# Attention inside a recurrent kernel: scores, mask and exponentials on 64, 128, 192 or 256 keys instead of 128 or 256

## The diff under test

The limit `L` now goes in steps of 64 keys: 64 in blocks 1 to 8, 128 in 9 to 16, 192 in 17 to 24 and 256 from 25 on. Score product, mask, row maximum and exponential work on `L` columns; the mask product covers the last 64 of them instead of the last 128. The products that turn the weights and mix the values keep tiles of 128 by 128, so the unused part of `pr` is set to zero once at the start. The code of a block is now written out in eleven bodies besides the first instead of eight (loops count as one body each).

```diff
+QUARTER = NBLK // 4
+G = T // 4
...
         def side_by_side(s, L, Lp):
-            return L == T and not (Lp == P and s == 0)
+            return L > P and not (Lp <= P and s == 0)
...
         def schedule(eng, iteration):
             iteration(0, True, 0, 0, None)
-            iteration(1, True, P, 0, None)
-            with eng.Fori(2, HALF + 1) as i:
+            iteration(1, True, G, 0, None)
+            with eng.Fori(2, QUARTER + 1) as i:
+                iteration(i, True, G, G, -2)
+            iteration(QUARTER + 1, True, P, G, -2)
+            with eng.Fori(QUARTER + 2, HALF + 1) as i:
                 iteration(i, True, P, P, -2)
-            iteration(HALF + 1, True, T, P, None)
-            with eng.Fori(HALF + 2, 3 * E + 3) as i:
-                iteration(i, True, T, T, -3)
+            iteration(HALF + 1, True, P + G, P, None)
+            with eng.Fori(HALF + 2, HALF + QUARTER + 1) as i:
+                iteration(i, True, P + G, P + G, -3)
+            iteration(HALF + QUARTER + 1, True, T, P + G, -3)
+            iteration(HALF + QUARTER + 2, True, T, T, -3)
             with eng.Fori(3 * E + 3, NBLK) as i:
                 iteration(i, True, T, T, None)
...
+        def blocks(L):
+            return -(-L // P)
...
             g.memset(kT[:], 0.0).then_inc(init, 1)
+            g.memset(pr[:], 0.0).then_inc(init, 1)
...
             def turned(v, s, n, L):
-                p, w = n % 2, 64 * (L // P) + P
+                p, w = n % 2, 64 * blocks(L) + P
...
             def score(v, s, n, L):
...
                 mm(bank[:, 0:L], qb[:, n % 4].rearrange("p h q -> p (h q)"), kT[:, h, b, 0:L], start=True, stop=False,
                    skip_group_check=True)
-                mm(bank[:, L - P:L], identb[:], maskb[:, L - P:L], start=False, stop=True,
+                mm(bank[:, L - G:L], identb[:], maskb[:, L - G:L], start=False, stop=True,
                    skip_group_check=True).then_inc(s_mm, 1)
...
             def turn(v, s, n, L):
-                for c in range(L // P):
+                for c in range(blocks(L)):
                     mm(bA[:, c * 64:(c + 1) * 64], pr[:, n % 2, c * P:(c + 1) * P], Cm[:, n % 2], start=True,
                        stop=True)
-                o = 64 * (L // P)
-                nc.tensor.transpose(bA[:, o:o + P], vT[:, h, b, L - P:L], ident).then_inc(at_mm, 1)
+                o, keys = 64 * blocks(L), P * blocks(L)
+                nc.tensor.transpose(bA[:, o:o + P], vT[:, h, b, keys - P:keys], ident).then_inc(at_mm, 1)
```

More of the change, by code:

```diff
@@ L394, in schedule @@
             iteration(NBLK + 1, False, 0, T, None)
-        assert HALF - 1 + 3 * E + 1 - HALF == 3 * E
+        assert HALF - 1 + 3 * E + 1 - HALF == 3 * E and HALF + QUARTER + 3 == 3 * E + 3
+        def blocks(L):
+            return -(-L // P)
         def g_at(c):
@@ L431, in _ @@
             g.memset(gtab[:, T:], 0.0).then_inc(init, 1)
-            pool.wait_ge(init, 14)
+            pool.wait_ge(init, 15)
             g.memset(d0z[:, :, 0:1], 0.0).then_inc(init, 1)
@@ L584, in _ @@
             act.reg_load(half_inv, RINV[0:1, :].bitcast(U32))
-            act.wait_ge(init, 16)
+            act.wait_ge(init, 17)
             inv = act.alloc_register("inv")
@@ L665, in iteration @@
                         round_weights(v, s, w)
-                    if L == T and Lp == P and 3 <= s < 3 + B:
+                    if L > P and 0 < Lp <= P and 3 <= s < 3 + B:
                         act.wait_ge(v0_mm, s - 2)
@@ L807, in _ @@
             v.tensor_copy(bt[:, :, :, 2], bn32[:]).then_inc(whp_rdy, 1)
-            dve.wait_ge(init, 16)
+            dve.wait_ge(init, 17)
             hl = h32[:, 1, :, 2].rearrange("p (k b) -> p k b", k=KC)
@@ L963, in iteration @@
                 v = counter(i)
-                late = L == T or (L == 0 and Lp == T)
+                late = L > P or (L == 0 and Lp > P)
                 for s in range(U):
@@ L969, in iteration @@
                     un = unit(s, L_T, L, Lp)
-                    if un and late and not (s == 0 and Lp == P):
+                    if un and late and not (s == 0 and Lp <= P):
                         join(v, s - 1, *un)
@@ L1202, in _ @@
             pe.wait_ge(whp_rdy, KC + 7)
-            pe.wait_ge(init, 16)
+            pe.wait_ge(init, 17)
             for bank in (bR, bZ):
@@ L1324, in turn @@
                     pe.wait_ge(v_rdy, v(0))
-                for c in range(L // P):
+                for c in range(blocks(L)):
                     mm(bA[:, c * 64:(c + 1) * 64], pr[:, n % 2, c * P:(c + 1) * P], Cm[:, n % 2], start=True,
                        stop=True)
-                o = 64 * (L // P)
-                nc.tensor.transpose(bA[:, o:o + P], vT[:, h, b, L - P:L], ident).then_inc(at_mm, 1)
+                o, keys = 64 * blocks(L), P * blocks(L)
+                nc.tensor.transpose(bA[:, o:o + P], vT[:, h, b, keys - P:keys], ident).then_inc(at_mm, 1)
             def mix(v, s, n, L):
                 b, h = at_unit(n)
-                w = 64 * (L // P)
+                w = 64 * blocks(L)
                 pe.wait_ge(at_cp, v(s - L_O - 7))
@@ L1337, in mix @@
                     mm(bO[:, 0:64], v0[:, b, h, :], As[:, n % 2, 0:64], start=True, stop=False)
-                mm(bO[:, 0:64], As[:, n % 2, w:w + P], As[:, n % 2, w - 64:w], start=(L == P),
+                mm(bO[:, 0:64], As[:, n % 2, w:w + P], As[:, n % 2, w - 64:w], start=(L <= P),
                    stop=True).then_inc(o_mm, 1)
@@ L1375, in iteration @@
                         step(v, s, 32, side_by_side(s, L, Lp))
-                        if L < T:
-                            reset_in(v, s + 1, L == T, side_by_side(s, L, Lp))
+                        if L <= P:
+                            reset_in(v, s + 1, L > P, side_by_side(s, L, Lp))
                     if isinstance(i, int) and i == 0:
@@ L1388, in iteration @@
                         variance(s - 3)
-                    if s == 0 and L == T:
+                    if s == 0 and L > P:
                         if w is not None:
@@ L1392, in iteration @@
                         else:
-                            pe.wait_ge(w_cp, U * (HALF - 1 if Lp == P else 3 * E))
+                            pe.wait_ge(w_cp, U * (HALF - 1 if Lp <= P else 3 * E))
                     if s == 0 and L:
@@ L1397, in iteration @@
                         project(v, range(3, 6))
-                    if L == T and Lp == P:
+                    if L > P and 0 < Lp <= P:
                         if s == 3:
@@ L1410, in iteration @@
                         update_in(v, s + 1)
-                        if L == T:
-                            reset_in(v, s + 1, L == T, side_by_side(s, L, Lp))
+                        if L > P:
+                            reset_in(v, s + 1, L > P, side_by_side(s, L, Lp))
                         candidate_in(v, s + 1)
```

## The program it belongs to

```python
# a GRU over the 256 tokens of x gives the attention its input, step by step
def cell(h, x):
    gi = x @ W_ih + b_ih
    gh = h @ W_hh + b_hh
    i_r, i_z, i_n = jnp.split(gi, 3, axis=-1)
    h_r, h_z, h_n = jnp.split(gh, 3, axis=-1)
    r = jax.nn.sigmoid(i_r + h_r)
    z = jax.nn.sigmoid(i_z + h_z)
    n = jnp.tanh(i_n + r * h_n)
    h_new = (1.0 - z) * n + z * h
    return (h_new, h_new)
...
# differential attention: 16 heads, each two score maps of head size 8
def causal_attn(q, k, v):
    scale = d ** (-0.5)
    scores = jnp.einsum('bqhd,bkhd->bhqk', q, k) * scale
    mask = jnp.tril(jnp.ones((s, s), dtype=bool))
    scores = jnp.where(mask[None, None], scores, jnp.finfo(scores.dtype).min)
    p = jax.nn.softmax(scores, axis=-1)
    return jnp.einsum('bhqk,bkhe->bqhe', p, v)
...
attn = rms_norm(attn1 - lam * attn2, ln_w, ln_b) * (1.0 - LAMBDA_INIT)
x = x + attn.reshape(b, s, D) @ Wo      # x is (4, 256, 256)
# then pooling over blocks, a layer norm and eight quantized experts
```

## Where the time went without the edit

| what | value |
|---|---|
| time, median of 3 runs | 838.96 us |
| the profiled execution's own time | 842.43 us |
| its span | 840.4 us |
| busy PE / VectorE / ScalarE / GpSimd | 741.0 / 687.3 / 473.3 / 278.3 us |
| PE busy in 150 to 200 us (128 keys) | 46.91 of 50 us |
| VectorE busy in 150 to 200 us | 44.28 of 50 us |
| PE busy in 500 to 550 us (256 keys) | 49.60 of 50 us |
| VectorE busy in 500 to 550 us | 44.54 of 50 us |
| granted TensorE clock in both stretches | 1.00 |

### Its profile

The page is one execution under the profiler, slowest core; times in us unless marked ns, Lnnn a source line. Parts: engine busy times, 40 slices in busy tenths (PEclk is TensorE's granted clock), DMA queues, the critical chain, the costliest instruction groups (busy, mean ns, idle before and its releaser), DMA issues.

```text
span 840.4 us, 38036 instructions
## 1 busy us (share of the span) xinstructions
PE 741.0 (88%) x12926; PEld 647.6 (77%) x12926; DVE 687.3 (82%) x3700; ACT 473.3 (56%) x1792; POOL 278.3 (33%) x692
## 2 busy tenths in 40 slices
PE   4466899999999999999999999999999998737985
PEld 2134899998899999998999999999999986515343
DVE  3845788888888888888988888888999977647695
ACT  2544366666666666666666666666565555115311
POOL 2330333334333333344333333333333341012440
PEclk9877599999999999999999999999999998655899
DMA  7100000000000000000000000000000000000000
GB/s 254 28 1 2 3 15 12 12 12 12 12 25 12 12 12 12 12 12 15 3 16 23 12 12 12 12 12 0 3 0 0 0 0 2 0 0 1 1 19 32
DMA packets 13185, 13.54 MB, mean 16 GB/s; under 512 B 2300, under 2 KB 12376, under 8 KB 13144
## 3 DMA queue, kind: packets, MB, share of 16 engines
q1 hardware_dynamic: 13144, 13.01, 5.0%
HBM read 11.96 MB, written 1.05 MB: 15 GB/s over the span
## 4 chain that ended last, share of the span: by engine, by line
PE 62%; DVE 21%; ACT 7%; issue 5%; POOL 2%; SPq 1%; DMA 1%; DVEq 0%; POOLq 0%; ACTq 0%
PE bank_A L1326 8%; PE bank_M L1313 6%; PE bank_S L1313 5%; PE bank_Z L1257 4%; PE bank_R L1275 4%; PE bank_O L1338 4%; PE bank_N L1285 4%; PE bank_P L1299 4%; PE bank_R L1257 3%; PE bank_A L1329 3%; PE bank_O L1337 2%; PE bank_R L1224 2%; DVE hp L860 2%; DVE nsum L860 2%; DVE ar_x L1008 2%
## 5 line engine op out<-in xcount | busy, mean ns | idle before, releaser
L500 POOL TENSOR_TENSOR qb<-qT,cf 128x128 f32<-128x128 f32 x256 | 120.0, 475 | 123.2 <-DVE hp L891 90.7
L1326 PE MATMUL bank_A<-Cm,pr 128*128 128x64 f32 x768 | 128.8, 277 | 0.5 <-ACT As L614 0.3
L1326 PEld LDWEIGHTS bank_A<-Cm,pr 128*128 128x128 f32 x768 | 106.8, 193 | 18.0 <-DVE Cm L930 1.2
L614 ACT COPY As<-bank_A 128x192 f32<-128x192 f32 (+1 forms) x256 | 88.1, 344 | 37.5 <-PE bank_A L1329 35.8
L1257 PE MATMUL bank_Z<-hp,whp 128*128 128x32 f16 x2048 | 93.1, 184 | 0.0
L1338 PE MATMUL bank_O<-As 128*128 128x64 f32 x512 | 92.7, 263 | 0.0
L1275 PE MATMUL bank_R<-hp,whp 128*128 128x32 f16 x2192 | 84.5, 182 | 8.5 <-DVE hp L891 6.0
L1285 PE MATMUL bank_N<-hp,whp 128*128 128x16 f16 x2048 | 89.4, 173 | 0.0
L598 ACT ACTIVATE tz<-zsum 128x8 f32<-128x8 f32 x256 | 53.8, 210 | 45.4 <-DVE zsum L860 45.4
L1338 PEld LDWEIGHTS bank_O<-As 128*128 128x128 f32 x512 | 78.9, 194 | 0.4 <-issue 0.2
L1313 PE MATMUL bank_S<-ar_k,qb 128*128 128x128 f32 (+1 forms) x256 | 74.4, 373 | 5.0 <-POOL qb L500 4.9
(11 more groups left out here) (348 smaller groups left out, 2180.6 us busy)
## 6 DMA issues: line engine op xcount, KB each, us to landing
ar_att<-in_L_ffn_wg SPq DMA_DIRECT2D x8, 256.0 KB, 2.6
ar_att<-in_L_ffn_wu SPq DMA_DIRECT2D x8, 256.0 KB, 2.7
ar_att<-in_L_ffn_wd SPq DMA_DIRECT2D x8, 256.0 KB, 2.7
xtb<-in_x SPq DMA_DIRECT2D x4, 256.0 KB, 5.0
out<-ar_v SPq DMA_DIRECT2D x32, 32.0 KB, 1.8
ar_whh<-in_L_cond_W_hh SPq DMA_DIRECT2D x1, 768.0 KB, 4.5
ar_wih<-in_L_cond_W_ih SPq DMA_DIRECT2D x1, 768.0 KB, 6.2
cf<-in_consts SPq DMA_DIRECT2D x1, 571.0 KB, 4.8
```

The source lines that it names most:

```text
L500: g.tensor_tensor(qb[:, n % 4], qT[:, h, :, b].unsqueeze(1).broadcast_to([P, SM, U]), C["qmask"].unsqueeze(2).broadcast_to([P, SM, U]), AL ...
L614: a.copy(As[:, p, 0:w], bA[:, 0:w]).then_inc(at_cp, 1)
L1326: mm(bA[:, c * 64:(c + 1) * 64], pr[:, n % 2, c * P:(c + 1) * P], Cm[:, n % 2], start=True, stop=True)
```

## Measured

Run time went up by 0.98%.

The changed kernel takes 846.30 us (median of 15 runs, 842.11 to 851.37) against 837.96 us (15 runs, 835.68 to 842.48): ratio 1.0098, 95% interval 1.0075 to 1.0122. It is slower by about 8 us. The profiled executions span 845.8 and 840.4 us.

What follows compares the result with a forecast made beforehand. The prediction took TensorE to bound blocks with 256 keys, and TensorE or the recurrence's VectorE and ScalarE loop, by step, those with 128. It summed 6 + 3 + 1 - 1 = 9 us off and forecast 830 us, 823.5 to 836.5.

Steps and rivals of the forecast that it cites:

- Which engine bounds the stage of 64 keys: Blocks 1 to 8: TensorE bounds only some two steps of eight, the recurrence's loop through VectorE and ScalarE the others.
- Blocks 1 to 8: 3 us off: 128 to 64 keys: score 0.08 us shorter, maximum about 75 ns, exponential about 65; 0.05 us per unit, 3 us.
- Blocks 17 to 24: 6 us off: 256 to 192 keys: TensorE could give 8.5 us, but the recurrence's loop shrinks less; 0.09 us per unit, 6 us.
- The half mask product in the other blocks: 1 us off: Blocks 9 to 16 and 25 to 32: at most 0.03 us a unit, 1 us for all 128 units.
- Late code of the extra bodies: 1 us back, or 846 us in the worst case: Three more bodies cost 1 us; at worst, late code costs some 3 us at each of four edges, ending at 846 us.

Runs made afterwards that it cites:

- another pair (837.96 and 835.49 us): Changed kernel without its 64-key stage (blocks 1 to 16 at 128 keys): 837.96 us; that kernel with mask product whole again in blocks 1 to 16: 835.49 us.

## Looking back

### Why the prediction was wrong

The prediction said 830 us, 8 us faster; the kernel became 8.3 us slower (846.30 against 837.96 us, ratio 1.0098, 1.0075 to 1.0122).

**The main cause** is TensorE's clock in blocks 1 to 8. With the score product cut to 64 columns TensorE has less to do between two steps of the recurrence, and the granted clock no longer stays at full speed (2.4 GHz): in blocks 2 to 8 it falls to 0.50 (1.2 GHz) seven times, for 6.8 to 10.2 us each. Blocks 1 to 8 have a mean clock of 0.78 instead of 0.94, that is 73 us at the lower level instead of 18 (2 x (1 - 0.78) x 164.95 and 2 x (1 - 0.94) x 151.46), and take 164.95 instead of 151.46 us. With the score product alone put back to 128 columns there, blocks 1 to 8 took 153.14 us and the kernel 838.41 us. With the score product alone narrowed in the kernel before, the kernel went from 837.17 to 843.36 us and the median clock of its runs from 0.933 to 0.913. Less work on the engine made the kernel slower, and more work made it faster. The five profiles of kernels with 128 score columns there have no new fall in blocks 2 to 8 or one, the two with 64 columns have five and seven.

The busy times of the two kernels are not far apart. Between two of the falls (171.10 to 184.50 us) the engine was busy for 12.38 of 13.40 us, 92%; in a block of the stage of 128 keys, where the clock stayed, it was busy for 17.78 of 18.80 us, 95%.

The page "TensorE: Matmul & The Clock Gate" of the Trainium skill says in "What's actually happening" that "the default state is throttled, and activity releases the throttle", with 1.2 and 2.4 GHz as the two levels; the trace agrees, with 0.50 and 1.00 and nothing between them but averages. In "A second HAM failure mode: psum-queue depth-cycling" it tells of a kernel, with wider products than these, in which small idle times between groups of matmuls let the clock swing between the two levels; blocks 2 to 8, with TensorE idle for 1.02 of the 13.40 us ahead of a fall and seven falls, agree with that.

Step by step:

- *Which engine bounds the stage of 64 keys.* It said that TensorE sets only some two steps of eight there and the recurrence's loop through VectorE and ScalarE the others. That was right in kind and low in number. In one block of the kernel before, the chain is on TensorE alone for three whole steps (from product to product into `bank_R` 2.41, 2.40 and 2.22 us) and leaves it in the others:

```profile
161.37 0.41 PE bank_R L1275 x16
163.78 0.41 PE bank_R L1275 x16
166.18 0.41 PE bank_R L1275 x16
...
167.03 0.25 DVE nsum L860
...
169.21 0.18 DVE nsum L860
...
177.92 0.42 PE bank_R L1275 x16
180.14 0.42 PE bank_R L1275 x16
```

- *The step that failed* is what followed. The prediction took TensorE's work in the shadow of the loop as free to take away, and had no term for the clock: it let the 1.00 that the profile showed in the kernel before stand for the kernel after. It didn't stand, as that work held the clock.
- *Blocks 1 to 8: 3 us off.* It counted 0.05 us per unit for a score product shorter by 0.08 us in some steps, a maximum shorter by 75 ns and an exponential shorter by 65. The score product lost 0.05 us. The other two got shorter by 67 and 55 ns and gave nothing that shows: with both narrow and all products of blocks 1 to 16 whole, the kernel took 836.04 us, and with neither 835.49 us, and its blocks at full clock took 18.74 us, against 18.77 in the kernel before. Instead of 3 us off, the stage cost 13.5 us.
- *Blocks 17 to 24: 6 us off.* The sign was right and the term twice too large: the profile gives 2.9 us, and with this stage as the only narrowing (and the half mask from there on) the kernel took 835.49 against 838.18 us (0.9965, 0.9936 to 0.9995). That is 0.045 us per unit where the prediction counted 0.09. Of the 0.13 us that it took TensorE to lose, 0.10 were there: from score to the end of the turning product its list went from 1.02 us (0.51, 0.06 and 0.45) to 0.92 us (0.42, 0.03 and 0.47), as the turning product grew. (0.105 and 0.03 us for 64 units are 8.6 us, not the 8.5 written; nothing hangs on it.) And TensorE stopped being the only bound: for some steps the chain of the kernel after runs through the loop of VectorE, at 2.21 us from one new state (`hp` L903) to the next, which narrower products don't shorten:

```profile
500.07 0.10 DVE hp L903
...
500.39 0.36 DVE nmx L929
500.75 0.17 DVE rsum L872
...
501.27 0.25 DVE nsum L872
...
501.86 0.20 DVE hp L872
502.06 0.11 DVE h L872
...
502.28 0.12 DVE hp L903
...
513.22 0.42 PE bank_S L1325 x2
513.67 0.47 PE bank_A L1338 x4
514.14 0.12 PE bank_A L1341
```

- *The half mask product in the other blocks: 1 us off.* Nearly nothing: blocks of 128 keys take 18.78 us before and after, and blocks 25 to 31 together 0.5 us less. In blocks of 128 keys the 0.03 us came back at once, as the turning product behind the mask took 0.25 instead of 0.22 us.
- *Late code of the extra bodies: 1 us back, or 846 us in the worst case.* The time met that worst case's number by luck, and not by its way: no run shows a cost of 3 us at an edge. The bodies were miscounted besides: there are four more (twelve instead of eight), not three. Kernels with the same twelve bodies but wide score products in blocks 1 to 8 took 836.04 and 838.41 us, and the blocks in which a new body starts show no jump: block 9 takes 18.91 us (18.81 before), block 18 20.14 us (20.02).

The whole run comes to about the same by an estimate. The mean clock of the profiled run before, 0.930 over 840.4 us, is 118 us at the lower level, and that of the run after, 0.902 over 845.8 us, is 166 us. The 48 us more at 0.25 us each are 12 us, less 3.4 us from blocks 17 to 31: 8.6 us, where the medians differ by 8.3. The price of 0.25 us is that of blocks 1 to 8, where 54 us more at half clock went with 13.5 us; a line through the 15 runs of the changed kernel, time against time at the lower level, has the same slope. It is not the price everywhere: the two profiled runs differ by 5.4 us only, as the tail behind the blocks was 4.3 us shorter in the one after, with 8 us less at the lower level. And the 13.5 us are from one pair of profiles: in another kernel, with the work of blocks 1 to 8 as before and only blocks 17 to 24 narrowed, they took 154.38 us, so the loss by profiles is 10.6 to 13.5 us.

What stays open: the narrower mask product in blocks 1 to 16 may take a smaller part of the clock by itself. With it (and the score product whole) the otherwise same kernel ran at a median clock of 0.922 and 838.41 us, without it at 0.929 and 836.04 us, but the intervals of their ratios overlap, and another pair (837.96 and 835.49 us) shows the same clock in both. Why the clock falls just where it does is open too, and so is what the order of mask and score product does, which was turned in the kernel of 843.36 us.

### What to carry to other kernels

An engine that waits in the shadow of another is not free of duties: work cut from TensorE there can cost it its clock, and more time than it saves. Before narrowing products in such a stage, ask who bounds the step: if it is mostly not TensorE, there is little to win and the clock to lose. The clock row of the kernel as it is gives no warning: here it showed no fall from block 3 to block 8. So try the narrower product by itself and read the clock row after it. Narrow where the chain stays on TensorE, and expect the gain to stop at the next loop's length.

### What the runs showed of the hardware that was not expected

- The falls are not chance alone: in the changed kernel each of blocks 5 to 8 has one begin in it, 6.83 us long, and takes 20.48 us. The clock goes down, TensorE becomes the bound and is busy all the time (6.00 of 6.00 us), the clock comes back, the loop bounds again, and it goes down anew.
- Half clock didn't slow all products alike. The 16 narrow products into `bank_R` took 0.43 us at half clock and 0.42 at full, while the score of 64 columns took 0.43 against 0.25 us and the turning product 0.48 against 0.25. That, and that part of what grew had stood in the loop's shadow, may be why 1 us at half clock cost 0.25 us and not 0.5; it wasn't added up.
- A shorter product can lengthen the next: with the mask product at 0.03 instead of 0.06 us the turning product behind it took 0.25 instead of 0.22 us. It goes with the mask and not with the score: with the score at 128 columns it took 0.25 us behind a mask product of 64 columns and 0.22 us behind one of 128. Its first weight load may have been hidden behind the longer mask product; that isn't shown.
